# Attention with an adjacency bias ahead of a mixture of experts: the adjacency laid out by keys on the host, and three steps moved

## The chip, the cores and the metric

One core of a Trainium2 chip runs the whole program. The metric is the device time of one execution in microseconds (us), lower is better. The engines are called PE (TensorE), DVE (VectorE), ACT (ScalarE), POOL (GpSimd) and SP (SyncE, which only issues transfers here).

## What is computed

x is (32, 256, 128) and adj is (32, 256, 256): 32 graphs ("batches") of 256 nodes with 128 features. A layer of attention with 8 heads of 16 features comes first, then a mixture of 8 experts of which each node uses 2.

```python
x = x + gnn(_layernorm(x), adj)       # Wq, Wk, Wv, Wo, bo
x = x + ffn(_layernorm(x))            # Wg, bg, W1, b1, W2, b2
# gnn:
scores = einsum('bhqd,bhkd->bhqk', q, k) / sqrt(16) + log(adjacency + 1e-06)[:, None]
out = einsum('bhqk,bhkd->bhqd', softmax(scores), v)
# ffn: the 2 highest of 8 gate scores, softmax over the 2, relu hidden layer of 512
```

All is fp32 at the outside. The kernel takes exp of the scores alone and multiplies it by (adj + 1e-06), which is the same as adding the logarithm ahead of exp.

## The kernel before, in words

Two stages follow each other. The **attention stage** loops over 32 batches, written as a software pipeline: the body of batch b does eight steps m = 0 to 7, and in each step every engine does a piece of attention for batch b and a piece of other work for batches b-3 to b+4. The order on each engine is written out by hand, and engines wait for one another by counting semaphores. Between the first and last bodies two batches form one turn of a hardware loop. The **expert stage** loops over 136 tiles of 128 rows. It isn't changed.

A batch has 8 groups: a half of the queries (128) and 2 heads. For group m + 2 PE makes scores for 2 heads (L930, in bf16 with q and k split in three parts stacked along the depth) into psS; DVE takes the maximum over keys (L750); ACT makes exp (L611, two instructions). For group m PE transposes the exp (four, L939) into psT, so that keys lie on the partitions; DVE multiplies psT by the adjacency (L785) into pT; and PE multiplies values by pT (L954) into psO, for two groups at once, a step or more later. psS and psT have two buffers each and pT four.

Other work in body b, by step:

- **Adjacency** (b+1 and b+2): SP loads adj_in with queries on the partitions (L427, for b+2). In step 6 PE transposes it in four blocks into psQ (L1032, for b+1), and ACT copies it with epsilon added into adjT (L673). DVE waits for that copy (s_a) at its first product of the batch.
- **Front** (b+3 and b+2): DVE takes mean and variance of x in steps 1 and 3 (L798, L810); POOL makes the reciprocal root and shift (L548 to L551) and the residual with its bias (L555); ACT normalises (L660, step 5). In step 0 PE transposes the result (L978) and ACT copies it as xT (L625). In **step 1** PE multiplies queries' and keys' weights by xT (L985, four matmul instructions in fp32) into psQ, ACT copies psQ in fp32 (L637), and in step 2 in bf16 (L644). POOL splits off the two remaining bf16 parts by three subtractions of 512 elements (L563 to L565). SP stores the parts (L431) and loads them back in another shape in six transfers (L441).
- **Rear** (b-1): ACT copies psO to o_sb (L619, step 0), PE transposes it (L992, step 2) into psR, DVE takes the reciprocals of the sums (L805, after its product of step 2) and divides (L760 into `on`, ahead of its product of step 3). PE transposes `on` (L1012, step 3), ACT copies onT (L647), PE multiplies by Wo and adds x (L1021, L1022, steps 4 and 5), ACT copies the sum to x1 (L654), and DVE takes mean and variance (L770, L827, step 6), from which POOL makes the factors (L571 to L574).
- **Gate and routing** (b-2, b-3): ACT normalises rows (L631, step 1), PE transposes them (L1000, step 2), ACT copies (L640), PE makes gate scores (L1006, step 3), DVE finds the two highest (L766, L817), compares their numbers with the expert numbers 0 to 7 in iota_e (L820, one-hot rows, step 5), PE counts (L1043, L1048), DVE makes positions (L834, L839) and one plus the exp of the gap (L776, den2, step 7). In step 0 of the next body it sums the positions over the experts (L755, fp32), and after its product it casts them to integers (L793). POOL adds 512 to the row numbers (L537), waits for the cast and scatters the rows to DRAM with four indirect transfers (L542), which its own cores prepare.

psX, psQ and psR are shared by several of these steps, so a writer waits until the last reader has ended; PE's product into psQ waits for ACT's copy of the adjacency (s_a) and the adjacency's transposes for the bf16 copy (s_qk). Where an engine waits, all that is behind it on the same engine waits too. POOL's order in a body is: scatter b-3, front factors and residual b+3, subtractions b+2, rear factors b-1. SP's order is: load x (b+4), load adjacency, store and load parts, write x1 out, and in some bodies load a piece of the experts' weights.

## Time and profile before

| | us |
|---|---|
| median of 3 runs | 808.41 (807.8 to 808.79) |
| the profiled execution | 807.96 |
| its span | 806.2 |
| PE busy in it | 708.1 (88%) |
| DVE busy | 594.3 (74%) |
| ACT busy | 592.4 (73%) |
| POOL busy | 569.4 (71%) |

The span is the time from the first to the last recorded instruction; 1.8 us of the execution lie around it. Shares are means over both stages. The attention stage takes somewhat over 500 us, the expert stage some 300. PE's busy time is modelled and its matmuls are pipelined, so 88% isn't 88% of its peak.

### The profile page before, as it was taken

To read this page: it belongs to the slowest core of one execution; us is meant where nothing else is said; L and a number is where in the kernel's file an instruction comes from. 1 tells how busy PE (TensorE), PEld (TensorE's weight loads), DVE (VectorE), ACT (ScalarE), POOL (GpSimd) and SP (SyncE) were. 2 spreads that over 40 slices of the span, in tenths; PEclk is the share of its full clock that TensorE was granted. 3 is DMA by queue.
4 is the path that set the end of the run, shared out by engine and by line. 5 is a ranking of instruction groups with operands and counts; after the bars stand their busy time and mean duration, and the time that the engine had idled before them with its cause. 6 is when DMAs were issued, how large, how long until landed. Compare 5 with 4: busy or idle time off the path is not lost.

```text
span 806.2 us, 29397 instructions
## 1 busy us (share of the span) xinstructions
PE 708.1 (88%) x7313; PEld 619.1 (77%) x7314; DVE 594.3 (74%) x1915; ACT 592.4 (73%) x1571; POOL 569.4 (71%) x707
## 2 busy tenths in 40 slices
PE   3599989989899899898998996399999999999994
PEld 1477777777777777777777774299999999999993
DVE  1478998989989999899998995366666555565552
ACT  3468888888888888888888884277777777677762
POOL 5635777877778777777787745376878778778685
PEclk9989999999999999999999997599999999999997
DMA  2956746455464564544645551244445444444453
GB/s 69 209 146 159 207 119 161 113 141 153 117 151 123 135 159 114 144 133 122 170 102 151 162 152 41 70 58 68 66 61 70 64 64 68 63 68 65 62 69 30
DMA packets 109764, 88.68 MB, mean 110 GB/s; under 512 B 12440, under 2 KB 99104, under 8 KB 109728
## 3 DMA queue, kind: packets, MB, share of 16 engines
q1 hardware_dynamic: 85056, 68.95, 33.0%
q0 software_dynamic: 24096, 19.03, 17.0%
q8 instruction: 17, 0.28, 0.1%
q10 hardware_dynamic: 576, 0.27, 0.1%
q14 instruction: 19, 0.16, 0.1%
HBM read 51.87 MB, written 36.32 MB: 109 GB/s over the span
## 4 chain that ended last, share of the span: by engine, by line
PE 57%; DVE 13%; issue 12%; DMA 6%; ACT 5%; POOL 3%; DVEq 2%; POOLq 1%; SPq 1%; ACTq 0%
PE psO L954 8%; PE psS L1086 7%; PE psT L1086 6%; PE psR L1098 6%; PE psQ L1098 6%; PE psT L939 5%; DVE pT L785 5%; PE psQ L985 4%; PE psS L930 4%; DMA out<-yw,xr 4%; ACT ex L611 3%; PE psR L992 2%; DVE onehot L820 2%; PE psR L1021 2%; PE psR L1012 2%
## 5 line engine op out<-in xcount | busy, mean ns | idle before, releaser
L591 POOL DMA_INDIRECT out<-yw,xr x136 | 211.7, 1557 | 76.7 <-DVE yw L904 39.6
L611 ACT ACTIVATE ex<-psS,nmax 128x256 f32<-128x256 f32 x512 | 214.5, 471 | 63.2 <-DVE nmax L750 52.7
L750 DVE TENSOR_REDUCE nmax<-psS 128x2 f32<-128x512 f32 x256 | 174.8, 683 | 53.3 <-PE psS L930 53.0
L542 POOL DMA_INDIRECT routed_rows<-rows,posi x128 | 127.1, 993 | 74.7 <-DVE posi L793 42.8
L785 DVE TENSOR_TENSOR pT<-psT,adjT 128x512 f32<-128x512 f32 x256 | 173.3, 677 | 0.6 <-PE psT L939 0.6
L939 PE MATMUL psT<-ident,ex 128*128 128x128 f32 x1024 | 155.8, 274 | 0.0
L892 DVE TENSOR_SCALAR hT<-psT,b1T 128x128 f32<-128x128 f32 x272 | 82.9, 346 | 97.0 <-PE psT L1086 96.2
L939 PEld LDWEIGHTS psT<-ident,ex 128*128 128x128 f32 x1024 | 121.4, 142 | 3.7
L930 PE MATMUL psS<-kp,qp 96*128 96x256 bf16 x512 | 99.7, 276 | 13.1 <-DMA kp<-qk_parts 11.7
L702 ACT ACTIVATE hT<-psS,b1T 128x128 f32<-128x128 f32 x272 | 83.7, 358 | 14.6 <-issue 12.2
L954 PE MATMUL psO<-pT,vaug 128*32 128x128 f32 x2048 | 82.9, 280 | 11.5 <-DVE pT L785 11.5
L1086 PE MATMUL psS<-xrT,w1s 128*128 128x128 f32 x544 | 86.9, 283 | 1.5
L712 ACT ACTIVATE w1s<-w1T 128x512 f32 x136 | 85.7, 630 | 0.0
L1086 PE MATMUL psT<-xrT,w1s 128*128 128x128 f32 x544 | 83.9, 277 | 0.0
L1086 PEld LDWEIGHTS psS<-xrT,w1s 128*128 128x128 f32 x544 | 72.2, 193 | 6.4 <-ACT hT L702 3.4
L954 PEld LDWEIGHTS psO<-pT,vaug 128*32 128x32 f32 x2048 | 48.4, 109 | 35.5 <-DVE pT L785 24.4
L1086 PEld LDWEIGHTS psT<-xrT,w1s 128*128 128x128 f32 x544 | 72.6, 194 | 0.0
L1098 PE MATMUL psR<-w2T,hT 128*128 x544 | 72.0, 275 | 0.4 <-issue 0.4
L1098 PE MATMUL psQ<-w2T,hT 128*128 x544 | 71.9, 275 | 0.0
L1098 PEld LDWEIGHTS psR<-w2T,hT 128*128 128x128 f32 x544 | 66.2, 192 | 0.6 <-issue 0.6
L1098 PEld LDWEIGHTS psQ<-w2T,hT 128*128 128x128 f32 x544 | 66.4, 193 | 0.0
L930 PEld LDWEIGHTS psS<-kp,qp 96*128 96x128 bf16 x512 | 48.3, 100 | 22.1 <-DMA kp<-qk_parts 12.7
(139 smaller groups left out, 1209.3 us busy)
## 6 DMA issues: line engine op xcount, KB each, us to landing
qk_parts<-parts SPq DMA_DIRECT2D x32, 384.0 KB, 2.7
xr<-routed_rows SPq DMA_DIRECT2D x136, 65.0 KB, 1.9
adj_in<-in_adj SPq DMA_DIRECT2D x32, 256.0 KB, 3.4
qp<-qk_parts SPq DMA_DIRECT2D x32, 192.0 KB
kp<-qk_parts SPq DMA_DIRECT2D x32, 192.0 KB
xin<-in_x SPq DMA_DIRECT2D x32, 128.0 KB, 3.2
qp<-qk_parts SPq DMA_DIRECT2D x32, 128.0 KB
kp<-qk_parts SPq DMA_DIRECT2D x32, 128.0 KB
```

The costliest lines, as they stand in the source:

```text
L542: g.indirect_dma_start(xs, bass.IndirectOffsetOnAxis(ap=posi[:, q, k:k + 1], axis=0), rows[:, q, c, s, :], None).then_inc(s_sc[q], DMA)
L591: g.indirect_dma_start(out, bass.IndirectOffsetOnAxis(ap=xr[:, v, D:D + 1].bitcast(U32), axis=0), yw[:, v, :], None, compute_op=ALU.add).t ...
L611: ins = s.activation(ex[:, m % 2, j * N:(j + 1) * N], psS[:, m % 2, j * N:(j + 1) * N], ACT.Exp, bias=nmax[:, m % 4, j:j + 1])
L702: ins = s.activation(hT[:, w, c * P:(c + 1) * P], psS[:, w, c * P:(c + 1) * P], ACT.Relu, bias=b1T[:, ds(e * FC + c, 1)])
L712: s.activation(w1s[:, w, :], w1T[:, ds(e * F, F)], ACT.Copy).then_inc(f_w1, 1)
L750: v.tensor_reduce(nmax[:, (m + 2) % 4, :], psS[:, m % 2, :].rearrange("p (j k) -> p j k", j=2), AX.X, ALU.max, negate=True).then_inc(s_max, 1)
L785: v.tensor_tensor(pT[:, m % 4, :].rearrange("p (j c q) -> p j c q", j=2, c=NC), psT[:, m % 2, :].rearrange("p (j c q) -> p j c q", j=2, c=NC),
L930: ins = t_.matmul(psS[:, m % 2, j * N:(j + 1) * N], qp[:, q, h0 + j, qc * P:(qc + 1) * P], kp[:, q, h0 + j, :], start=True, stop=True)
L939: ins = t_.transpose(psT[:, m % 2, k * P:(k + 1) * P], ex[:, m % 2, k * P:(k + 1) * P], ident[:, :])
L954: ins = t_.matmul(psO[r:r + VW, col:col + P], vaug[:, q, c, h0 + j, :], pT[:, (2 * g + j // 2) % 4, at:at + P], start=(c == 0), stop=(c == ...
L1086: ins = t_.matmul(h, w1s[:, w, c * P:(c + 1) * P], xrT[:, w, :], start=True, stop=True)
L1098: ins = t_.matmul(ps[:, 0:D], hT[:, w, c * P:(c + 1) * P], w2T[:, ds(e * (FC * D) + c * D, D)], start=(c == 0), stop=(c == FC - 1))
```

## The change

- The host hands over the adjacency as adj_t: for each batch 128 rows (a key within its half) of 512 numbers, ordered by half of the queries, half of the keys, query. It is loaded as it is (2 KB in a row in each partition), one batch ahead instead of two, after SP has seen that DVE has done all products of the batch before. PE's four transposes, ACT's copy, the buffer adjT and two semaphores go.
- DVE's product becomes one instruction that adds epsilon to the adjacency in SBUF and multiplies by psT in PSUM.
- The expert numbers are made at the very start and copied once by DVE into a corner of psX (PSUM), where L820 reads them.
- The sum over the one-hot rows is written as integers at once, after the product of step 0; posf and the cast go.
- PE: the query/key product moves from step 1 to step 2, the transposes of o_sb from step 2 to step 1. ACT: the fp32 copy of q and k moves to step 2, behind the copy of x2T, the bf16 copy to step 3, behind the copy of onT. DVE: the reciprocal moves ahead of the product of step 2, the division behind it.

```diff
@@ -420,12 +416,15 @@
                     small_weights()
+                if has(b, 1, NB):
+
+                    _, q = use(i, par, 1)
+                    ge_apart(sp, s_mul, GR * b)
+                    src = adj_t[b + 1] if isinstance(b, int) else adj_t[ds(b + 1, 1)].rearrange("o p k -> (o p) k")
+                    sp.dma_start(adj_in[:, q, :], src).then_inc(s_adjin[q], DMA)
                 if has(b, 2, NB):
 
                     h, q = use(i, par, 2)
-                    ge_apart(sp, s_ap, b + 1)
-                    sp.dma_start(chunks(adj_in[:, q, :]), batch_of(adj_v, b + 2)).then_inc(s_adjin[q], DMA)
-
                     ge_apart(sp, s_parts, b + 3)
...
@@ -493,6 +492,8 @@
                                  base=0, pattern=[[-1, P]], channel_multiplier=1))
+            link.count(g.iota(iota_e[:, :], pattern=[[1, E]], base=0, channel_multiplier=0,
+                              allow_small_or_imprecise_dtypes=True))
             link.count(g.memset(neg_half[:, :], -0.5))
...
@@ -631,20 +632,20 @@
                         ins.then_inc(s_x2, 1)
-                    if m == 1 and has(b, 2, NB):
-                        act.wait_ge(s_qkp, b + 3)
-                        ge(act, s_parts, b + 2)
-                        s.activation(qk[:, :], psQ[:, :], ACT.Copy).then_inc(s_qf, 1)
                     if m == 2 and has(b, -2, NB):
                         act.wait_ge(s_x2tp, b - 1)
                         s.activation(x2T[:, :], psX[:, 0:N], ACT.Copy).then_inc(s_x2t, 1)
                     if m == 2 and has(b, 2, NB):
+                        act.wait_ge(s_qkp, b + 3)
+                        ge(act, s_parts, b + 2)
+                        s.activation(qk[:, :], psQ[:, :], ACT.Copy).then_inc(s_qf, 1)
+                    if m == 3 and has(b, -1, NB):
+                        act.wait_ge(s_ontp, b)
+                        s.activation(onT[:, :], psR[:, 0:N], ACT.Copy).then_inc(s_ont, 1)
+                    if m == 3 and has(b, 2, NB):
                         h, q = use(i, par, 2)
                         ge(act, s_store[q], DMA * h)
                         s.activation(part_of(q, 0), halves(psQ), ACT.Copy).then_inc(s_qk, 1)
-                    if m == 3 and has(b, -1, NB):
-                        act.wait_ge(s_ontp, b)
-                        s.activation(onT[:, :], psR[:, 0:N], ACT.Copy).then_inc(s_ont, 1)
                     if m == 4 and has(b, -2, NB):
...
@@ -666,12 +667,6 @@
                         ins.then_inc(s_gexp, 1)
-                    if m == 6 and has(b, 1, NB):
-                        _, q = use(i, par, 1)
-                        act.wait_ge(s_ap, b + 2)
-                        ge(act, s_mul, GR * b)
-                        s.activation(adjT[:, q, :, :], psQ[:, :].rearrange("p (c k) -> p c k", c=NC),
-                                     ACT.Identity, bias=adj_eps[:, 0:1]).then_inc(s_a, 1)
                     if m == 7 and has(b, 1, NB):
...
@@ -729,6 +724,7 @@
                 dve.wait_ge(s_wt, 1)
+                v.tensor_copy(psX[:, N:N + E], iota_e[:, :]).then_inc(s_wts, 1)
                 v.tensor_scalar(*by_depth(0), float(HD) ** -0.5, None, ALU.mult).then_inc(s_wts, 1)
...
@@ -752,14 +748,12 @@
                         link.after()
-                        link.count(v.tensor_reduce(posf[:, :, :], possel[:, :, :, :], AX.X, ALU.add))
                         link.count(v.tensor_tensor(rows[:, qe, :, 1, D + 1:D + 2], rows[:, qe, :, 0, D + 1:D + 2],
                                                    egap[:, :].unsqueeze(2), ALU.mult))
-                    if m == 3 and tail:
-                        link.after()
-                        v.tensor_tensor(on[:, :].rearrange("p (k d) -> p k d", d=HD),
-                                        psR[:, :].rearrange("p (k w) -> p k w", w=VW)[:, :, 0:HD],
-                                        rec[:, :].unsqueeze(2).broadcast_to([P, 16, HD]), ALU.mult).then_inc(s_on, 1)
+                    if m == 2 and tail:
+                        dve.wait_ge(s_otp, b)
+                        link.count(v.reciprocal(rec[:, :].unsqueeze(2),
+                                                psR[:, :].rearrange("p (k w) -> p k w", w=VW)[:, :, HD:HD + 1]))
                     if m == 4 and last:
...
@@ -779,18 +773,22 @@
                         if m == 0:
-                            dve.wait_ge(s_a, b + 1)
+                            h0, q0 = use(i, par, 0)
+                            ge_apart(dve, s_adjin[q0], DMA * (h0 + 1))
                         dve.wait_ge(s_t, G + 1)
                         ge(dve, s_av, G - 3 if m % 2 else G - 2)
-                        v.tensor_tensor(pT[:, m % 4, :].rearrange("p (j c q) -> p j c q", j=2, c=NC),
-                                        psT[:, m % 2, :].rearrange("p (j c q) -> p j c q", j=2, c=NC),
-                                        adjT[:, par, :, qc * P:(qc + 1) * P].unsqueeze(1)
-                                        .broadcast_to([P, 2, NC, P]), ALU.mult).then_inc(s_mul, 1)
+                        v.scalar_tensor_tensor(out=pT[:, m % 4, :].rearrange("p (j k) -> p j k", j=2),
+                                               in0=adj_in[:, par, qc * N:(qc + 1) * N].unsqueeze(1)
+                                               .broadcast_to([P, 2, N]), scalar=ADJ_EPS,
+                                               in1=psT[:, m % 2, :].rearrange("p (j k) -> p j k", j=2),
+                                               op0=ALU.add, op1=ALU.mult).then_inc(s_mul, 1)
 
                     if m == 0 and end:
                         link.after()
                         dve.wait_ge(s_x2c, b - 2)
-                        v.tensor_copy(posi[:, qe, :], posf[:, :, :].rearrange("p c s -> p (c s)")).then_inc(s_pos, 1)
+                        with nc.allow_low_precision(reason="row numbers below 2**17: sums of one term and zeros"):
+                            v.tensor_reduce(posi[:, qe, :].rearrange("p (c s) -> p c s", c=NC), possel[:, :, :, :],
+                                            AX.X, ALU.add).then_inc(s_pos, 1)
                     if m == 1 and front:
...
@@ -801,9 +799,10 @@
                     if m == 2 and tail:
-                        dve.wait_ge(s_otp, b)
-                        link.count(v.reciprocal(rec[:, :].unsqueeze(2),
-                                                psR[:, :].rearrange("p (k w) -> p k w", w=VW)[:, :, HD:HD + 1]))
+                        link.after_apart()
+                        v.tensor_tensor(on[:, :].rearrange("p (k d) -> p k d", d=HD),
+                                        psR[:, :].rearrange("p (k w) -> p k w", w=VW)[:, :, 0:HD],
+                                        rec[:, :].unsqueeze(2).broadcast_to([P, 16, HD]), ALU.mult).then_inc(s_on, 1)
                     if m == 3 and front:
...
@@ -818,7 +817,7 @@
                         v.tensor_tensor(
-                            onehot[:, :, :, :], iota_e[:, :].unsqueeze(1).unsqueeze(1).broadcast_to([P, NC, SLOTS, E]),
+                            onehot[:, :, :, :], psX[:, N:N + E].unsqueeze(1).unsqueeze(1).broadcast_to([P, NC, SLOTS, E]),
                             topi[:, :, 0:SLOTS].unsqueeze(3).broadcast_to([P, NC, SLOTS, E]),
...
@@ -917,7 +916,7 @@
             t_.transpose(psX[:, 0:E], wg_raw[:, :], ident[0:E, 0:E]).then_inc(s_wt, 1)
-            pe.wait_ge(s_wts, 4)
+            pe.wait_ge(s_wts, 5)
 
...
@@ -977,14 +976,14 @@
                         ins.then_inc(s_xTp, 1)
-                    if m == 1 and has(b, 2, NB):
+                    if m == 2 and has(b, 2, NB):
                         _, q = use(i, par, 2)
                         pe.wait_ge(s_xT, b + 3)
-                        ge(pe, s_a, b + 1)
+                        ge(pe, s_qk, b + 2)
                         for k in range(2):
                             ins = t_.matmul(psQ[:, k * N:(k + 1) * N], wT[:, k, :], xT[:, q, :], start=True, stop=True)
                         ins.then_inc(s_qkp, 1)
-                    if m == 2 and has(b, -1, NB):
+                    if m == 1 and has(b, -1, NB):
                         pe.wait_ge(s_o, b)
...
@@ -1023,15 +1022,6 @@
                             ins.then_inc(s_y, 1)
-                    if m == 6 and has(b, 1, NB):
-                        h, q = use(i, par, 1)
-                        pe.wait_ge(s_adjin[q], DMA * (h + 1))
-                        ge(pe, s_qk, b + 3 if has(b, 2, NB) else b + 2)
-                        for c in range(NC):
-                            for c0 in range(NC):
-                                ins = t_.transpose(psQ[:, c * N + c0 * P:c * N + (c0 + 1) * P],
-                                                   adj_in[:, q, c0 * N + c * P:c0 * N + (c + 1) * P], ident[:, :])
-                        ins.then_inc(s_ap, 1)
                     if m == 6 and has(b, -2, NB):
...
@@ -1114,7 +1104,10 @@
     FC = F // P
-    return {**inputs, "ffn_W1t": W1.transpose(2, 0, 1).reshape(P, E * F),
+    adj = np.asarray(inputs["adj"])
+    B, N, _ = adj.shape
+    adj_t = adj.reshape(B, N // P, P, N // P, P).transpose(0, 4, 1, 3, 2).reshape(B, P, -1)
+    return {**inputs, "adj_t": adj_t, "ffn_W1t": W1.transpose(2, 0, 1).reshape(P, E * F),
             "ffn_b1t": b1.reshape(E * FC, P).transpose(1, 0),
```

## Rows read from the trace of the kernel before

**Rows 1.** Table of stretches: stretch, length, busy us of each engine, clock, DMA

```profile
200.00:300.00 100.00, 90.72 (x1071) 74.96 (x1069) 91.08 (x287) 85.57 (x222) 75.34 (x116) 1.00 0.52 134
500.00:806.00 306.00, 274.56 (x2332) 264.50 (x2332) 171.54 (x587) 196.28 (x550) 221.15 (x149) 0.95 0.45 63
```

**Rows 2.** Timeline of PE: first scores of batches 2, 30 and 31 (start, length)

```profile
56.72 0.38 PE L930 MATMUL psS<-kp,qp 96*128 96x256 bf16 x2
...
461.79 0.38 PE L930 MATMUL psS<-kp,qp 96*128 96x256 bf16 x2
...
474.69 0.38 PE L930 MATMUL psS<-kp,qp 96*128 96x256 bf16 x2
```

**Rows 3.** Timeline of PE in a steady batch; idle before and releaser in brackets

```profile
265.55 1.13 PE L985 MATMUL psQ<-xT,wT 128*128 128x256 f32 x4 [0.69 <-ACT xT L625]
266.52 0.38 PE L930 MATMUL psS<-kp,qp 96*128 96x256 bf16 x2
```

**Rows 4.** Timeline of ACT in the same batch

```profile
263.90 0.60 ACT L619 ACTIVATE o_sb<-psO 128x512 f32<-128x512 f32 x1 [0.36 <-PE psO L954]
...
265.11 0.39 ACT L625 ACTIVATE xT<-psX 128x256 f32<-128x256 f32 x1
...
269.04 0.59 ACT L644 ACTIVATE parts<-psQ 128x512 bf16<-128x512 f32 x1
```

**Rows 5.** Timeline of DVE over the end of one batch and the start of the next

```profile
254.03 0.26 DVE L805 RECIPROCAL rec<-psR 128x16 f32<-128x16 f32 x1 [0.31 <-PE psR L992]
...
259.33 0.68 DVE L820 TENSOR_TENSOR onehot<-iota_e,topi 128x32 bf16<-128x32 f32 x1
...
262.40 0.15 DVE L776 TENSOR_SCALAR den<-egap 128x2 f32<-128x2 f32 x1
...
263.06 0.17 DVE L839 TENSOR_TENSOR possel<-onehot,posn 128x32 f32<-128x32 bf16 x1
...
264.58 0.15 DVE L793 CAST posi<-posf 128x4 uint32<-128x4 f32 x1
...
266.94 0.69 DVE L750 TENSOR_REDUCE nmax<-psS 128x2 f32<-128x512 f32 x1 [0.63 <-PE psS L930]
```

**Rows 6.** Timeline of POOL over the same stretch

```profile
256.53 0.22 POOL L548 TENSOR_SCALAR var_e<-mv 128x2 f32<-128x2 f32 x1 [0.59 <-DVE mv L810]
...
258.80 1.16 POOL L563 TENSOR_TENSOR rest<-qk,parts 128x512 f32<-128x512 f32 x1
...
261.15 1.16 POOL L565 TENSOR_TENSOR parts<-rest,parts 128x512 bf16<-128x512 f32 x1
...
265.57 1.08 POOL L542 DMA_INDIRECT routed_rows<-rows,posi  x1 [1.25 <-DVE posi L793]
```

**Rows 7.** Timeline of POOL where DVE had been done for long

```profile
82.45 0.22 POOL L548 TENSOR_SCALAR var_e<-mv 128x2 f32<-128x2 f32 x1 [0.34 <-DVE mv L810]
...
501.75 1.08 POOL L542 DMA_INDIRECT routed_rows<-rows,posi  x1 [0.32 <-POOL rows L537]
```

**Rows 8.** View by source line: lengths in ns, least/median/most, first and last start

```profile
L820 DVE TENSOR_TENSOR onehot<-iota_e,topi x32: 180/676/685, 71.0 to 505.4; 128x32 bf16<-128x32 f32 x32
...
L904 DVE TENSOR_SCALAR yw<-yb,xr x136: 285/287/628, 525.4 to 795.2; 128x128 f32<-128x128 f32 x136
```

**Rows 9.** Groups by shape: count, busy us, mean ns of one, idle before

```profile
L785 DVE TENSOR_TENSOR pT<-psT,adjT 128x512 f32<-128x512 f32 x256 | 173.3, 677 | 0.6 <-PE psT L939 0.6
...
L673 ACT ACTIVATE adjT<-psQ,adj_eps 128x512 f32<-128x512 f32 x32 | 21.9, 685 | 1.2 <-PE psQ L1032 1.2
L1032 PE MATMUL psQ<-ident,adj_in 128*128 128x128 f32 x128 | 21.9, 296 | 0.0
...
L869 DVE SCALAR_TENSOR_TENSOR tab_row<-ta,tb 1x136 int32<-1x136 f32 x1 | 0.3, 289 | 0.0
```

**Rows 10.** Timeline of SP's queue in the same batch

```profile
255.45 0.38 SPq L427 DMA_DIRECT2D adj_in<-in_adj  x1
```

**Rows 11.** The page, transfers: size of each, us from issue to landing

```profile
adj_in<-in_adj SPq DMA_DIRECT2D x32, 256.0 KB, 3.4
```

13 lines of the change are left out of this document (4 added, 9 removed).

## The prediction, made before the changed kernel was timed

> **What bounds it now.** First the table of stretches [rows 1]: between 200 and 300 us PE is busy 90.7 us, DVE 91.1, ACT 85.6, POOL 75.3, at the full clock; from 500 us on the expert stage runs, which the change doesn't touch. So all of a gain lies in the attention stage. Its pace: the first scores of batch 2 start at 56.72 and those of batch 30 at 461.79 [rows 2], so 28 batches take 14.47 us each; the next takes 12.90, when the front work for later batches has ended.
>
> No engine is full, so the second look is for what stands between them. PE's timeline [rows 3]: the query/key product (L985) waits 0.69 us for ACT's copy of xT, and the scores queued behind it start only at 266.52. ACT finishes xT at 265.50 [rows 4]. On DVE [rows 5] the maximum at 266.94 waits 0.63 us for exactly those scores, and the reciprocal 0.31 for the transposes of o, which also stand behind the product. With 91.1 of 100 us busy, DVE does 13.2 us of work in 14.47, and 1.3 us of waits. POOL [rows 6] waits 1.25 us for DVE's row numbers before its first scatter, 0.59 for the variances. Where it need not wait, these gaps are 0.32 and 0.34 [rows 7].
>
> **The one-hot comparison** (L820) is the odd row: 180 ns at best, 676 in the median [rows 8]. At 259.33 it ends at 260.01, and POOL's subtraction from 258.80 ends at 259.96 [rows 5, 6]. So a DVE instruction with both inputs in SBUF stood still until POOL's large one had ended, and another such pair may do the same. This decides my sum below.
>
> **The change, part by part**, for one steady batch.
> 1. Adjacency transposes and copy go. PE loses four matmuls (128 in all are 21.9 us busy, less some overlap: 0.5 us a batch) and ACT its 685 ns copy [rows 9]. ACT has 14 us in 100 idle already, so its part counts only as shorter queues. DVE's first product of a batch now waits for the adjacency's transfer. SP issues that at 255.45, some 8 us ahead of the batch [rows 10], and it lands in 3.4 us [rows 11]. Its new condition, that the products of the batch before are done, has been true for long by then, so it costs 0, and SP still issues as many transfers in the same places. Were that cover gone, DVE would stand for a landing, up to 3.4 us. The first batch's load comes one round of SP later, but still a round ahead of its product, so 0 there too.
> 2. The product becomes an add and multiply in one instruction. No row shows that shape with one PSUM source. The plain product takes 677 ns for 512 elements, the combined form 289 ns for 136 elements in one partition [rows 9]: 388 ns for 376 elements more, one element per 1.03 ns, the same pace for both. I take 677, so 0; the bounds are -10 ns and +533 ns (one more cycle per element at that pace). The Trainium skill's Vector Engine (DVE) Microarchitecture Reference (Points that are easy to get wrong) says that this form runs at half rate with two SBUF sources that aren't bf16. The L869 row has just that, fp32 and both in SBUF, and doesn't show half rate; here one source is in PSUM as well. By that rule, stretched to this operand, the time would be the slower rival's below.
> 3. Expert numbers in PSUM: L820 keeps one SBUF input and falls from 676 to about 180 ns, 0.50 us off DVE. The bounds are 0 and 0.50. The one copy that fills PSUM costs about 0.15 us once, at the start, ahead of the weights.
> 4. The sum over the one-hot rows is written as integers at once: the cast at 264.58 (0.15 us, overlapping its neighbours) goes, the sum moves into its place behind the product. DVE wins 0.07 (bounds 0 and 0.15); POOL gets its numbers no later.
> 5. The query/key product moves from step 1 to step 2 and the transposes of o take its place. Their input is there when ACT's copy of o has ended, at 263.90 + 0.60 = 264.50 [rows 4], and PE reaches them at about 264.7, so PE no longer stands 0.69 us, the scores come at about 265.3 instead of 266.52, and DVE's waits of 0.63 and 0.31 have no cause. Behind the product now stand only the transposes of the second norm's rows; their copy on ACT, the product's copies and DVE's gate follow 0.1 to 0.3 us tighter. The bf16 copy of q and k moves to step 3 of ACT, from 269.04 [rows 4] to about 270.5 in the old time; POOL needs it at 258.80 + 14.47 = 273.3, so 0, with over 2 us of cover.
> 6. The normalised rows of the attention output move ahead on DVE (reciprocal before the product of step 2, the division after it): the same work, 0.3 to 0.6 us earlier for PE's transposes.
>
> **The sum.** DVE: 13.2 - 0.50 - 0.07 = 12.6 us of work; PE: 13.1 - 0.5 = 12.6. Going round the chain with these durations I find 12.8 to 13.0, small waits included. Now POOL, which was slack and loses nothing: 14.47 - (1.25 - 0.32) - (0.59 - 0.34) = 13.29 us at its own pace [rows 6, 7]. And a ring appears. DVE's product of one-hot and positions (L839) has two SBUF inputs. It starts at 263.06, 0.75 us after POOL's last subtraction ended (261.15 + 1.16 = 262.31) [rows 5, 6]. If DVE comes round faster than POOL, it starts inside that subtraction and must stand till its end. The ring from there: 0.05 to get free; 1.50 from L839's end (263.23) to the cast's end (264.73), less 0.07; 0.84 to the first scatter at 265.57; from there to the last subtraction's end 262.31 + 14.47 - 265.57 = 11.21, less the 0.25 of needless wait. Sum 13.28, which is POOL's own pace too. With small losses on both sides I take 13.4: 28 x 1.07 = 30.0 us. The two last batches have no subtractions; they lose PE's and ACT's adjacency work, between 0 and 1.2 us together, I take 1.0. The start: 0.5 gained by the transposes at half clock, 0.15 lost. Together 31.4 of the profiled execution's 807.96 us (its span 806.2 and 1.8 around it), 776.6; the median of the runs shown is 0.45 above that execution, so **777 us**. Its own range is 771 to 784 (13.2 to 13.65 a batch).
>
> **Rivals.**
> A. *A second place to stand.* The small one-input operation den2 (L776, start 262.40 [rows 5]) comes 0.09 us after POOL's last subtraction. Shifted, it falls into it or into the gap of 0.07 before it. Against its standing: it has one input. For it: L904, a tensor_scalar with one fp32 tile in SBUF, takes 285 ns at best but up to 628 [rows 8] beside POOL's scatters. It stands 0.66 us ahead of L839, so the ring grows by that to 13.94, with losses 14.0: 28 x 0.47 + 1.35 = 14.5 less, 794 us. The Trainium skill's page SBUF — State Buffer (Who interferes with whom) says a tensor_scalar can use both ports and then excludes GpSimd and is excluded. By that rule it is this case.
> B. *No ring, and POOL's gap shrinks further*, so the chain of DVE and PE sets 12.9 to 13.1: 28 x 1.5 = 42, 766 us. For it: their work is 12.6. Against: POOL's count of its own waits.
> C. *Slower: the combined instruction costs an extra cycle per element.* Place: L785, eight a batch, all on DVE. Price 8 x 0.533 = 4.3 us; DVE becomes 16.9 us, 2.4 more than now over 32 batches: 885 us. It decides from 677 + (14.47 - 12.6) / 8 = 0.91 us an instruction. Against it: the pace of L869.
> D. *No change:* the comparison still stands behind POOL with one SBUF input and the new order opens another hole of 0.6 us (ACT's norm copy before PE's gate product), so the period stays at 14.4: 806 us. Against: L785 itself has one input in SBUF and keeps its 0.68 us beside all of POOL's work, so it is unlikely.
>
> **How the numbers follow.** Forecast 0.62, A 0.18, B 0.11, C 0.05, D 0.04. What runs of this kernel can tell from no change is about 0.2%, 1.6 us. The range takes in the forecast, A and B with their bounds: 766 to 798; C and D stay out. Faster by more than 0.2%: 0.92; same 0.03; slower 0.05.
>
> **What would show it.** L1032 and L673 gone; L785 a SCALAR_TENSOR_TENSOR near 677 ns (0.9 or more: C); L820 near 180 ns in every batch, and in its place L839 (forecast) or L776 (A) with durations of 300 to 1100 ns; PE without its wait before L985 and DVE without the 0.63 and 0.31; POOL's share up from 75% to about 81% in the steady stretch, its first scatter's gap down toward 0.8 or less and its variance gap at 0.34; the distance between first scores of successive batches at 13.2 to 13.65. A distance under 13.1 makes the ring wrong; one above 14.2 with no long small operation on DVE means a wait that I have overlooked, most likely PE on ACT in steps 2 and 3, or the loads of q and k, which start behind POOL's last subtraction.

## The result and the profile after

| | before | after |
|---|---|---|
| median of the runs of one chip, us | 808.6 (807.8 to 808.82) | 782.07 (780.5 to 783.18) |
| ratio, 95% interval | | 0.9673 (0.9658 to 0.9687) |
| span of the profiled execution, us | 806.2 | 779.3 |
| mean clock of TensorE, as a share | 0.971 | 0.976 |

The kernel is faster by 26.5 us. The forecast said 777, and 771 to 784 as its own range, so the total lies inside. The way there is not the forecast's: the ring that sets the pace (a chain of work and waits that closes on itself once a batch) runs over another instruction than the one named.

First, where the time went. The timeline of PE after, the first scores of batches 2, 30 and 31 (start, length):

```profile
53.95 0.38 PE L929 MATMUL psS<-kp,qp 96*128 96x256 bf16 x2
...
436.47 0.39 PE L929 MATMUL psS<-kp,qp 96*128 96x256 bf16 x2
...
449.40 0.39 PE L929 MATMUL psS<-kp,qp 96*128 96x256 bf16 x2 [0.61 <-DMA kp<-qk_parts]
```

Against [rows 2] the 28 batches now take (436.47 - 53.95) / 28 = 13.66 us each instead of 14.47, which is 22.6 us. What lies ahead of batch 2 shrank by 56.72 - 53.95 = 2.77. From batch 30 to 31 nothing changed (12.93 for 12.90). The rest of the difference of the two spans, 26.9, lies between there and the expert stage: 1.6. So the steady stretch gave less than forecast (22.6 for 30.0), and start and end gave more (4.3 for 1.35).

The table of stretches after (stretch, length, busy us of each engine in the order PE, PEld, DVE, ACT, POOL, clock, DMA share, GB/s):

```profile
200.00:300.00 100.00, 92.26 (x1114) 75.74 (x1117) 95.96 (x304) 83.32 (x228) 80.45 (x127) 1.00 0.57 149
...
500.00:779.00 279.00, 264.12 (x2266) 255.54 (x2264) 161.88 (x536) 188.89 (x530) 210.48 (x136) 0.99 0.49 63
```

DVE is busy 96.0 of 100 us [rows 1 has 91.1]. It looks like the bound, and is not. The groups by shape (count, busy us, mean ns of one, idle before) and the view by source line (lengths in ns: least, median, most; first and last start) show what the 96 us are made of:

```profile
L780 DVE SCALAR_TENSOR_TENSOR pT<-adj_in,psT 128x512 f32<-128x512 f32 x256 | 170.8, 667 | 0.7 <-PE psT L938 0.6
...
L770 DVE TENSOR_SCALAR den<-egap 128x2 f32<-128x2 f32 x32 | 21.8, 681 | 0.0
```

```profile
L770 DVE TENSOR_SCALAR den<-egap x32: 156/804/992, 70.2 to 479.5; 128x2 f32<-128x2 f32 x32
...
L819 DVE TENSOR_TENSOR onehot<-psX,topi x32: 182/184/191, 67.1 to 478.5; 128x32 bf16<-128x32 f32 x32
...
L838 DVE TENSOR_TENSOR possel<-onehot,posn x32: 176/178/192, 70.9 to 479.8; 128x32 f32<-128x32 bf16 x32
```

The one-hot comparison is cured in every batch, 184 ns where it had 676 [rows 8]. The product with positions (L838), on which the forecast put the new wait, never stands (to stand means here: to be on DVE, counted as busy, without getting on). The addition for den2 (L770), two elements in each partition, now takes 804 ns in the median where it can do it in 156. About 0.65 us (804 - 156 ns) in each 13.7 of "busy" DVE is thus standing still; its work is 13.69 x 0.96 - 0.65 = 12.5 us, as forecast (12.6). Now the timelines of one steady batch, DVE first (start, length, idle before and its releaser in brackets), and POOL:

```profile
254.13 0.69 DVE L746 TENSOR_REDUCE nmax<-psS 128x2 f32<-128x512 f32 x1 [0.35 <-PE psS L929]
...
258.56 0.18 DVE L819 TENSOR_TENSOR onehot<-psX,topi 128x32 bf16<-128x32 f32 x1
...
261.34 0.82 DVE L770 TENSOR_SCALAR den<-egap 128x2 f32<-128x2 f32 x1
262.08 0.67 DVE L780 SCALAR_TENSOR_TENSOR pT<-adj_in,psT 128x512 f32<-128x512 f32 x1
262.67 0.18 DVE L838 TENSOR_TENSOR possel<-onehot,posn 128x32 f32<-128x32 bf16 x1
...
264.11 0.17 DVE L790 TENSOR_REDUCE posi<-possel 128x4 uint32<-128x32 f32 x1
```

```profile
251.40 1.08 POOL L543 DMA_INDIRECT routed_rows<-rows,posi  x1 [0.96 <-DVE posi L790]
...
256.32 0.24 POOL L549 TENSOR_SCALAR var_e<-mv 128x2 f32<-128x2 f32 x1
...
258.62 1.17 POOL L564 TENSOR_TENSOR rest<-qk,parts 128x512 f32<-128x512 f32 x1
...
260.98 1.16 POOL L566 TENSOR_TENSOR parts<-rest,parts 128x512 bf16<-128x512 f32 x1
...
265.09 1.08 POOL L543 DMA_INDIRECT routed_rows<-rows,posi  x1 [1.17 <-DVE posi L790]
```

POOL's last subtraction runs from 260.98 to 262.14. The den2 addition starts inside it, at 261.34, and ends at 262.16, 0.02 later: it stood for the whole rest of it. In the other steady batches of this trace it ends 0.01 to 0.03 us behind that subtraction too. Behind it DVE does the product, the selected positions and the rest, and has the row numbers at 264.11 + 0.17 = 264.28. POOL's scatter starts on them at 265.09. From one scatter to the end of the last subtraction is 262.14 - 251.40 = 10.74. The ring closes: 0.02 + (264.28 - 262.16 = 2.12) + 0.81 + 10.74 = **13.69 us**, the distance of the two scatters. That the terms add up shows only that the chain is closed; that it sets the pace is what the runs below try.

On PE the wait ahead of the query/key product [rows 3] is gone. A new one has come, behind the den2 addition:

```profile
252.53 1.13 PE L984 MATMUL psQ<-xT,wT 128*128 128x256 f32 x4
...
262.81 0.64 PE L953 MATMUL psO<-pT,vaug 128*32 128x128 f32 x16 [0.99 <-DVE pT L780]
```

### The profile page after: what moved, and what is told of

Read it like the earlier page. It is cut to its first block, busy times and chain, and to the rows that moved or that the text cites. A ratio compares the mean times of both kernels' runs of the same rounds, so it can differ in the third digit from the quotient of the medians.

```text
span 779.3 us, 29017 instructions
## 1 busy us (share of the span) xinstructions
PE 687.7 (88%) x7185; PEld 599.8 (77%) x7186; DVE 589.5 (76%) x1884; ACT 563.6 (72%) x1539; POOL 570.4 (73%) x707
## 4 chain that ended last, share of the span: by engine, by line
PE 49%; DMA 13%; DVE 13%; issue 11%; POOL 8%; SPq 3%; POOLq 1%; DVEq 1%; ACT 1%; ACTq 0%
PE psS L1076 6%; PE psT L938 6%; PE psO L953 6%; PE psT L1076 5%; PE psR L1088 5%; PE psQ L1088 5%; DMA out<-yw,xr 5%; PE psS L929 4%; DVE pT L780 4%; DMA kp<-qk_parts 3%; PE psQ L984 3%; DVE nmax L746 3%; DMA qk_parts<-parts 2%; DVE den L770 2%; SPq L440 2%
## 5 line engine op out<-in xcount | busy, mean ns | idle before, releaser
L780 DVE SCALAR_TENSOR_TENSOR pT<-adj_in,psT 128x512 f32<-128x512 f32 x256 | 170.8, 667 | 0.7 <-PE psT L938 0.6
L929 PEld LDWEIGHTS psS<-kp,qp 96*128 96x128 bf16 x512 | 42.5, 99 | 29.8 <-DMA kp<-qk_parts 15.8
```

Source lines behind the costliest of these rows:

```text
L780: v.scalar_tensor_tensor(out=pT[:, m % 4, :].rearrange("p (j k) -> p j k", j=2), in0=adj_in[:, par, qc * N:(qc + 1) * N].unsqueeze(1) .bro ...
L929: ins = t_.matmul(psS[:, m % 2, j * N:(j + 1) * N], qp[:, q, h0 + j, qc * P:(qc + 1) * P], kp[:, q, h0 + j, :], start=True, stop=True)
```

## The experiments

The theory after the result: **the pace is the ring over den2**, and behind it stand, in this order, the same ring over the product with positions, POOL's own pace (13.29 by my count), and DVE's and PE's chain. The rival: DVE is simply full (96%), its order costs this, and den2's length is a symptom. Besides, each part of the change had to be weighed by itself. All ratios are against the kernel before, on the same chip. "Period" is the distance between the starts of ACT's copy of o (o_sb) in successive steady batches.

### Den2 made one element wide

```diff
-v.tensor_scalar(den2[:, :], egap[:, :], 1.0, None, ALU.add)
+for c in range(NC):
+    v.tensor_scalar(den2[:, c:c + 1], egap[:, c:c + 1], 1.0, None, ALU.add)
```

> The changed kernel with den2 made by two instructions of one element per partition instead of one of two. Ring theory (den2 stands until POOL's third subtraction ends, and POOL's next scatter waits for what DVE does after it): if a one-element form does not stand, the standing moves to the next pair with two SBUF inputs, the product of one-hot and positions, 0.6 us later, so the ring shortens by about 0.5 us a batch, from 13.7 to 13.2; 28 batches x 0.5 = 14 us less, about 768 us against 782. Rival 1 (the 0.8 us of den2 is covered, DVE's and PE's own work sets 13.7): no change or 0.1 us a batch more, 782 to 785. Rival 2 (the one-element form stands too): den2's first half shows 0.8 us, 782 to 785.

Measured: 778.26 us (776.74 to 780.35), ratio 0.9622 (0.96 to 0.9644). One batch on DVE and on POOL, and the groups by shape:

```profile
248.83 0.20 DVE L771 TENSOR_SCALAR den<-egap 128x1 f32<-128x1 f32 x2
```

```profile
248.51 1.16 POOL L566 TENSOR_TENSOR parts<-rest,parts 128x512 bf16<-128x512 f32 x1
```

```profile
L839 DVE TENSOR_TENSOR possel<-onehot,posn 128x32 f32<-128x32 bf16 x32 | 9.9, 308 | 0.1
L771 DVE TENSOR_SCALAR den<-egap 128x1 f32<-128x1 f32 x64 | 6.5, 143 | 0.0
```

The same additions on the same data, begun inside the subtraction as before (248.83, where it runs from 248.51 to 249.67), take 143 ns each when they are one element wide. So the 804 ns were standing, not work, and the rival falls in so far. The product with positions now stands now and then, as the theory had it. But the gain is 3.8 us where 14 were expected, and the period is irregular, 13.1 to 14.0, near 13.45 in the mean (one batch of 16.45 left out, in which PE waits 2.05 us for the loads of q and k; the next kernel has one of 15.76). A new wait shows in the list of PE's waits between 120 and 420 us (engine, line, what it waited for: us in total, times, longest), where the changed kernel had one case of 0.5:

```profile
PE psS L930 <- DMA kp<-qk_parts: 9.9, 19, 0.9
PE psO L954 <- DVE pT L781: 7.2, 28, 0.6
```

The first of the two lines is the loads of q and k. Their store starts behind POOL's last subtraction.

### Positions in PSUM as well

On top of the one before, the positions go into psQ, free at that time, so that the product of one-hot and positions has only one input in SBUF:

```diff
-v.tensor_tensor(posn[:, :, :], psR[...], base[...], ALU.add)
+v.tensor_tensor(psQ[:, 0:NC * E].rearrange(...), psR[...], base[...], ALU.add)
...
-    posn[:, :, :].unsqueeze(2).broadcast_to([P, NC, SLOTS, E]),
+    psQ[:, 0:NC * E].rearrange("p (c e) -> p c e", c=NC).unsqueeze(2)
+    .broadcast_to([P, NC, SLOTS, E]),
```

> As the one before, and the positions lie in PSUM (in psQ, idle then), so the product of one-hot and positions has one SBUF input. Ring theory: nothing on DVE stands behind POOL any more; the period is the longest of POOL's own pace (13.67 less what its gaps can shrink, about 0.5 to 0.8, so 12.9 to 13.2) and DVE's work (about 12.8): 12.9 to 13.2, 761 to 769 us. Rival (engine work sets the pace): 782 to 785.

Measured: 777.05 us (776.21 to 778.63), ratio 0.961 (0.9588 to 0.9631). A miss by 8 us and more. Nothing stands on DVE any more (143 and 179 ns), yet the period is about 13.5. The timelines of DVE and of POOL tell whose it is:

```profile
209.73 0.18 DVE L791 TENSOR_REDUCE posi<-possel 128x4 uint32<-128x32 f32 x1
```

```profile
210.25 0.24 POOL L538 TENSOR_SCALAR rows<-rows 128x4 int32<-128x4 int32 x1
211.34 1.08 POOL L543 DMA_INDIRECT routed_rows<-rows,posi  x1 [0.85 <-POOL rows L538]
...
224.97 1.08 POOL L543 DMA_INDIRECT routed_rows<-rows,posi  x1 [0.91 <-POOL rows L538]
...
238.34 1.08 POOL L543 DMA_INDIRECT routed_rows<-rows,posi  x1 [0.85 <-POOL rows L538]
```

The row numbers were ready at 209.91, 1.4 us before the scatter. POOL waited for nobody and still sat idle 0.85 to 0.91 us ahead of it. Scatter to scatter is 13.63 and 13.37: POOL's **own** pace is 13.5, not 13.29. I had taken 0.32 for that gap, from the one place in the trace of before where POOL looked free [rows 7]. That place is one of the last batches: no subtraction precedes the scatter there, and the body lies outside the hardware loop. In the loop, the addition of every other body has a further 0.24 us without a releaser ahead of it, and the one between (210.25 above) has none, which is most of the difference between the two distances.

### The third subtraction cut to a few elements

```diff
-g.tensor_tensor(part_of(q, 2), halves(rest), part_of(q, 1), ...
+g.tensor_tensor(part_of(q, 2)[:, :, 0:4], halves(rest)[:, :, 0:4], part_of(q, 1)[:, :, 0:4], ...
```

> The changed kernel with POOL's third subtraction cut from 512 to 8 elements a partition; the third bf16 part of q and k is left out but for those (it is zero, set once at the start, some 2 us). POOL's last large instruction then ends some 1.1 us before den2 comes. Ring theory: den2 falls to 0.15 us, the period to what DVE and PE need, 12.7 to 13.0; 28 x 0.8 = 22 us less, 757 to 765 with the 2 us at the start. Rival (engine work sets the pace): den2 may fall, the period stays at 13.7, 782 to 785.

This kernel leaves out the third bf16 part of q and k but for 8 elements in each partition. Measured: 762.05 us (759.88 to 766.1), ratio 0.9419 (0.9392 to 0.9446), period 13.04, constant. Rows of the stretch and the group of den2:

```profile
200.00:300.00 100.00, 95.76 (x1161) 78.86 (x1163) 95.69 (x315) 87.53 (x239) 76.62 (x130) 1.00 0.59 151
```

```profile
L771 DVE TENSOR_SCALAR den<-egap 128x2 f32<-128x2 f32 x32 | 5.1, 161 | 0.0
```

Here den2 is still two elements wide and takes 161 ns. Without the big subtraction beside it, it doesn't stand. This is also the floor of DVE and PE: with POOL out of the way they do 13.04 us, both busy nearly 96%. The prediction's "12.8 to 13.0" for this chain was 0.04 too low at its top. This run alone doesn't tell den2's ring from POOL's own pace, since it takes 1.1 us of work off POOL as well.

### The expert numbers back in SBUF

```diff
-psX[:, N:N + E].unsqueeze(1).unsqueeze(1).broadcast_to([P, NC, SLOTS, E]),
+iota_e[:, :].unsqueeze(1).unsqueeze(1).broadcast_to([P, NC, SLOTS, E]),
```

> The changed kernel with the expert numbers read from SBUF again. Ring theory: the comparison stands behind POOL again (it comes at the start of POOL's first subtraction, 258.56 against 258.62), up to 0.5 to 1.1 us, and den2 then comes 0.5 us later, still inside the third subtraction, and stands for less; most of the price is paid out of den2's standing: 13.7 to 13.8 a batch, 782 to 786 us. Rival (each stand adds its own time): plus 0.5 us a batch or more, 796 us or above.

Measured: 781.77 us (781.36 to 782.44), ratio 0.9672 (0.9652 to 0.9692), the same as the changed kernel. The groups:

```profile
L770 DVE TENSOR_SCALAR den<-egap 128x2 f32<-128x2 f32 x32 | 21.5, 671 | 0.0
...
L819 DVE TENSOR_TENSOR onehot<-iota_e,topi 128x32 bf16<-128x32 f32 x32 | 7.5, 235 | 0.1
```

The time came as expected, but not by the path expected, on which the comparison stands in every batch and den2 stands for less. With two SBUF inputs again, the comparison takes 0.18 to 0.19 us in all the steady batches, as with the numbers in PSUM: in this order it starts 0.02 to 0.05 us ahead of POOL's first subtraction. The 235 ns of the mean come from a few batches at the start and the end of the stage (up to 1.15 us), and den2's steady 0.8 us is unchanged. The period is 13.70 in both. In this order of steps the numbers in PSUM are worth nothing.

### POOL's index addition a body earlier

In the kernel with both operations freed, the addition (L538) that stands between POOL's norm work and its first scatter is made one round earlier, ahead of the subtractions:

```diff
-index = rows[:, q, :, :, D].bitcast(I32)
-link(g.tensor_scalar(index, index, float(2 * N), None, ALU.add))
...
+if has(b, -2, NB):
+    h, q = use(i, par, -2)
+    ge_apart(pool, s_sc[q], DMA * NC * SLOTS * h)
+    index = rows[:, q, :, :, D].bitcast(I32)
+    link.count(g.tensor_scalar(index, index, float(2 * N), None, ALU.add))
```

> The kernel e2_both_free with POOL's addition of 512 to the row numbers taken out of the place right ahead of the scatters and done a body earlier, behind the residual. In e2 POOL never waited for DVE: it took 13.5 us a batch by itself, of which 0.85 to 0.91 lay between that addition and the first scatter. POOL's-own-pace theory: that gap falls by 0.3 to 0.6, the period to 13.0 to 13.2, which is near DVE's 13.04; 766 to 770 us against 777. Rival (the gap belongs to the first scatter itself, whatever stands ahead of it): no change, 775 to 778.

Measured: 775.99 us (775.22 to 776.83), ratio 0.9594 (0.9578 to 0.961). A miss by 6 us. The period alternates between 13.09 and 13.8: every other batch PE waits for the loads of q and k, as this line of its timeline shows:

```profile
242.85 0.39 PE L936 MATMUL psS<-kp,qp 96*128 96x256 bf16 x2 [0.99 <-DMA kp<-qk_parts]
```

The rival's number (775 to 778) fits, but not its cause: in the fast batches the scatter starts 0.59 us after the arithmetic ahead of it and 0.82 after DVE's row numbers, so POOL's gap did shrink. Where the loads are in time, the batch runs at the 13.09 of DVE and PE. So a third limit lies between POOL's pace and theirs: subtractions, store, load, scores.

### The parts one at a time, on the kernel before

**The moved steps alone** (query/key product behind step 2, transposes of o ahead of it, the copies and the division with them; adjacency and numbers as before):

```diff
-if m == 1 and has(b, 2, NB):
+if m == 2 and has(b, 2, NB):
...
-if m == 2 and has(b, -1, NB):
+if m == 1 and has(b, -1, NB):
```

> The kernel before with the moved steps alone: query/key product and o's transposes on PE, the three copies on ACT, reciprocal and division on DVE. Theory that the order filled PE's hole: DVE's waits of 0.63 and 0.31 us go and its own chain would allow 13.6; den2 and the one-hot product behind POOL keep it at 13.7 to 14.0: 786 to 794 us. Rival (the moved order is worth something only once PE and ACT have lost the adjacency): within 3 us of 807.6.

Measured: 786.96 us (784.09 to 787.3), ratio 0.9734 (0.9718 to 0.9751), period 13.77. The groups:

```profile
L784 DVE TENSOR_TENSOR pT<-psT,adjT 128x512 f32<-128x512 f32 x256 | 171.6, 670 | 0.2 <-PE psT L939 0.2
L775 DVE TENSOR_SCALAR den<-egap 128x2 f32<-128x2 f32 x32 | 19.5, 608 | 0.0
L820 DVE TENSOR_TENSOR onehot<-iota_e,topi 128x32 bf16<-128x32 f32 x32 | 7.6, 238 | 0.1
```

The moved steps alone bring 21.9 us against the kernel before on the same chip, of the 26.5 of the whole change. They also shift the comparison out of POOL's subtraction (238 ns) and den2 into it (608 ns). Against this run, the kernel of the section on the expert numbers back in SBUF has the adjacency's part and the dropped cast on top of the moves: ratio 0.9672 against 0.9734, with intervals that don't meet, so these two together are worth some 5 us there (period 13.70 against 13.77, the rest outside the steady stretch).

**The adjacency part alone**, with everything that the diff has of it (host layout, load, product with the added epsilon; no transposes on PE, no copy on ACT):

```diff
-    v.tensor_tensor(pT[...], psT[...], adjT[...], ALU.mult)
+    v.scalar_tensor_tensor(out=pT[...], in0=adj_in[...], scalar=ADJ_EPS,
+                           in1=psT[...], op0=ALU.add, op1=ALU.mult)
```

> The kernel before with the adjacency's part alone (host layout, no transposes, no copy, epsilon added in the product). PE loses 0.5 and ACT 0.68 us a batch, but both lie in steps 6 where DVE is the full one, and PE still waits 0.69 us for xT. Theory that DVE's chain sets the pace: 0 to 0.3 us a batch, 799 to 808. Rival (PE's work counts wherever it lies): 0.5 a batch, 793 or less.

Measured: 813.01 us (809.1 to 821.16), ratio 1.0061 (1.0029 to 1.0092), periods of 14.50 and 14.58 in turn. 799 to 808 was expected. So it gains nothing; its median is 4.1 us above that of the kernel before on the same chip (808.89). The ten runs differ with TensorE's granted clock: the four from 809.1 to 810.01 us have 0.971 to 0.972, the six from 812.88 to 821.16 have 0.958 to 0.968, and the 13 of the kernel before 0.971 to 0.975. The profiled execution, one of the four, has a span of 808.1, 1.9 above that of before, and of that 1.6 in one batch of 16.12; there the granted clock is 0.82 to 0.84 between 190 and 200 us, with 1.00 on either side, and the query/key product takes 1.94 us instead of 1.13. PE's timeline has that product, and the reason why nothing is gained in the other batches:

```profile
193.01 1.94 PE L983 MATMUL psQ<-xT,wT 128*128 128x256 f32 x4 [0.69 <-ACT xT L627]
...
264.94 0.65 PE L952 MATMUL psO<-pT,vaug 128*32 128x128 f32 x16 [0.83 <-DVE pT L782]
...
267.38 0.91 PE L983 MATMUL psQ<-xT,wT 128*128 128x256 f32 x3 [0.77 <-ACT xT L627]
```

PE's busy share between 200 and 300 us falls from 90.72 [rows 1] to 87.59, and ACT's from 85.57 to 80.86. That is the work foreseen, 0.45 us a batch on PE and 0.68 on ACT. But the wait for xT stays, 0.77 or 0.69 in turn where it was 0.69 [rows 3], and PE waits 0.83 for DVE's product ahead of L952.

**The expert numbers in PSUM alone** (the L819 line of the changed kernel, with its one copy at the start):

```diff
-onehot[:, :, :, :], iota_e[:, :].unsqueeze(1).unsqueeze(1).broadcast_to([P, NC, SLOTS, E]),
+onehot[:, :, :, :], psX[:, N:N + E].unsqueeze(1).unsqueeze(1).broadcast_to([P, NC, SLOTS, E]),
```

> The kernel before with the expert numbers in PSUM alone. Lock theory: the comparison falls from 676 to 184 ns, but all behind it comes 0.5 us earlier, and den2, which came 0.09 us after POOL's third subtraction had ended, now comes 0.4 inside it and stands for about 0.4: den2 shows about 0.55 us, and nearly nothing is won: 804 to 808 us. Rival (0.5 us a batch is won): 793 to 795.

Measured: 803.34 us (802.9 to 805.38), ratio 0.9942 (0.9926 to 0.9959), period 14.30.

```profile
L779 DVE TENSOR_SCALAR den<-egap 128x2 f32<-128x2 f32 x32 | 7.3, 228 | 0.0
L823 DVE TENSOR_TENSOR onehot<-psX,topi 128x32 bf16<-128x32 f32 x32 | 5.8, 181 | 0.1
```

In the old order the cure of the comparison takes 0.40 us off it in the mean (585 ns down to 181) and wins 0.21 of a batch, for 5.5 us in all, where nearly nothing was expected. Of the rest 0.07 shows as standing of den2 (228 ns for 156), which now starts 0.2 us inside the subtraction, and not 0.4 as expected. Where the remainder went no row here shows; PE's wait ahead of the query/key product is 0.69 us as before.

Side by side, from the starts of ACT's copy of o:

| kernel | steady period | batches 0 to 2 | last three batches |
|---|---|---|---|
| before | 14.51 | 27.91 | 39.31 |
| adjacency alone | 14.54 | 27.87 | 39.13 |
| numbers alone | 14.30 | 27.72 | 39.30 |
| moves alone | 13.77 | 25.40 | 37.48 |
| after | 13.70 | 25.45 | 37.70 |

The moves gave nine tenths of the steady gain, 0.74 of 0.81 us, and nearly all of what start and end gave.

### POOL's order, for what is left

The residual sum with the bias (0.73 us of POOL, ahead of the subtractions at 257.93 in the changed kernel) is put behind them, in the changed kernel, with nothing else touched:

```diff
-g.tensor_tensor(chunks(x1[...]), chunks(xin[...]), bo_bc[...], ALU.add)
...
+g.tensor_tensor(chunks(x1[...]), chunks(xin[...]), bo_bc[...], ALU.add)
```

> The changed kernel with POOL's residual (0.72 us) moved from ahead of the three subtractions to behind them; nothing left out. Ring theory: from the first scatter to the end of the third subtraction it is 10.0 instead of 10.74 us, so den2 no longer stands (0.15 to 0.3 us) and the ring alone would allow 13.0. But POOL's own work is unchanged, and where it never waited (e1, e2) it took 13.4 to 13.5 a batch: so 13.4 to 13.5, 774 to 778 us. Rival (only the ring counts, the 13.5 of e1 and e2 came from the late loads of q and k): 13.05 to 13.2, 764 to 768.

Measured: 774.59 us (773.77 to 775.72), ratio 0.959 (0.9574 to 0.9607), periods of 13.31 and 13.60. Den2 falls to 492 ns in the mean; it still ends with the subtraction, but the row numbers are ready 1.16 us and more ahead of the scatter, so its standing costs nothing here. The subtractions, and with them the store of q and k, come 0.73 us earlier in POOL's round, with no work saved. The mean period, 13.46, is POOL's own pace again. So two edits that have nothing in common, one on DVE (den2 in two) and one on POOL's order, each take den2's ring off, and both end at POOL's own pace of 13.46 to 13.5.

With the index addition a body earlier as well (only the order on POOL is touched):

```diff
-link(g.tensor_scalar(index, index, float(2 * N), None, ALU.add))
...
+if has(b, -2, NB):
+    ...
+    link.count(g.tensor_scalar(index, index, float(2 * N), None, ALU.add))
```

> As e9, and the addition of 512 to the row numbers a body earlier as in e5, so that POOL's own pace is about 13.0. Both kinds of limit are then at or below DVE's 13.04: 13.04 to 13.2, 763 to 768 us. If it stays at 13.4 or more, a limit is left that I have not named.

Measured: 772.08 us (770.29 to 773.29), ratio 0.9556 (0.9533 to 0.9579), a miss by 4. The next kernel has the same order on POOL, and its timeline shows why.

With den2 split and the positions in PSUM besides, all four together:

```diff
-v.tensor_scalar(den2[:, :], egap[:, :], 1.0, None, ALU.add)
+for c in range(NC):
+    v.tensor_scalar(den2[:, c:c + 1], egap[:, c:c + 1], 1.0, None, ALU.add)
...
-v.tensor_tensor(posn[:, :, :], psR[...], base[...], ALU.add)
+v.tensor_tensor(psQ[:, 0:NC * E].rearrange(...), psR[...], base[...], ALU.add)
```

> e5 (den2 in two, positions in PSUM, index early) with the residual behind the subtractions. In e5 every other batch took 13.8, PE waiting for the loads of q and k, which start behind the third subtraction. Theory that this was the last ring: the loads come 0.7 us earlier and the period falls to 13.09 in all batches, 764 to 767 us. Rival (the alternation comes from POOL's scatters): 774 to 777.

Measured: 769.88 us (767.77 to 771.79), ratio 0.9526 (0.95 to 0.9552), the best of the kernels that compute everything, 12 us under the changed kernel and about 3 over what was expected. The timelines of POOL and of DVE:

```profile
205.63 1.08 POOL L542 DMA_INDIRECT routed_rows<-rows,posi  x1 [0.59 <-issue]
...
217.84 0.20 POOL L583 TENSOR_TENSOR shift<-shift,minus 128x2 f32<-128x2 f32 x1
219.01 1.08 POOL L542 DMA_INDIRECT routed_rows<-rows,posi  x1 [0.97 <-issue]
...
232.06 1.08 POOL L542 DMA_INDIRECT routed_rows<-rows,posi  x1 [0.59 <-issue]
```

```profile
217.36 0.18 DVE L799 TENSOR_REDUCE posi<-possel 128x4 uint32<-128x32 f32 x1
```

A gap of 0.97 or 0.59, in turn, stands ahead of the first scatter though the index addition no longer precedes it, and "issue" says that no releaser was found. DVE's row numbers are ready at 217.54, 1.47 us ahead of the scatter at 219.01, and 1.0 us or more ahead in the other steady batches. So POOL still waits for nobody, and its own pace is the distance of its scatters, 13.38 and 13.05 in turn, 13.21 in the mean: even here it sets the pace, above the 13.04 of DVE and PE. In the kernel one step back (residual and addition moved, nothing else) the mean period was 13.3, for 13.46 ahead of it; the addition's 0.24 us and the whole gap were expected. PE's wait for q and k is down to 5.1 us between 120 and 420 (10.1 with both operations freed alone), and most batches take 13.1 us, about every second one 13.2 to 13.7.

## Why the prediction came out as it did

The total was within the stated range and the sign right. That the total held is in part luck: den2's ring, which is what came, was priced by the forecast at 794 us, outside its range. A ring shorter than priced (13.66 for 14.0 a batch, 9.5 us) and a start and end worth 3.0 us more brought the time back into it. By its steps:

1. **Adjacency.** The work went as counted, 0.45 us of PE and 0.68 of ACT, and SP's new place costs nothing in the changed kernel. Alone, no time came of it: a ratio of 1.0061. On top of the moves, with the dropped cast, it is worth some 5 us (0.9734 to 0.9672), of which the steady period shows 0.07 a batch, 2 us. The prediction counted these terms in PE's and ACT's work but let neither set the steady pace, rightly, and leaned on them for 1.0 us at the end, wrongly: the last batches gain 1.8 us in the kernel with the moves alone, and 0.2 in this one.
2. **The combined instruction** takes 667 ns against 677 (and 670 with the moves alone), so 0 was right and rival C is out. The rule of the Trainium skill's Vector Engine (DVE) Microarchitecture Reference (Points that are easy to get wrong) is on half rate with two SBUF sources that aren't bf16; this instruction has one source in PSUM, and its 667 ns show no half rate.
3. **Numbers in PSUM**: 676 to 184 ns, as forecast, in every batch. The 0.50 us did not reach the time. In the old order they are worth 0.21 a batch, in the new order 0: there the comparison doesn't meet a subtraction in the steady batches, with its numbers in SBUF either (0.18 us).
4. **The cast** is gone. The sum over the one-hot rows takes 0.17 us and no cast follows it; no run weighed it alone.
5. **The move of the query/key product** did what was said: PE's 0.69 is gone and DVE's maximum of step 2 no longer waits 0.63. A wait of 0.35 at the next maximum stays (254.13 above). With the other moved steps this is the mechanism of the gain, 0.74 of 0.81 us a batch by their own run.
6. **The normalised rows** went with it, as did the transposes of o; the three moves weren't tried apart.
7. **The ring.** Its kind was right: DVE comes round faster than POOL, and a small operation with its place behind POOL's last subtraction stands until that ends. Its place was wrong, and this is the step that failed: the den2 addition, which the forecast let pass because it has one input. That was rival A, to which I gave 0.18. The Trainium skill's page SBUF — State Buffer (Who interferes with whom) says that a tensor_scalar can go through both ports and then excludes GpSimd. The trace agrees: 804 ns beside the subtraction, 161 without it. Advanced Engine Details and Errata (2x-2p Requirements), also of the Trainium skill, wants for the two-port mode the outermost dimension that isn't one even in source and destination, or odd, above one and equal in both; two elements a partition meet that and one does not, and the run with one element has 143 ns. All I had to go by for such an instruction was L904 in the expert stage (up to 628 ns [rows 8]), and I weighed it too low.
8. **The ring's size.** Rival A came to 13.94 before its losses, 14.0 with them; the ring measures 13.69. Of the difference of 0.25, 0.22 lies in one stretch, from the scatter to the last subtraction's end: 10.74 where I had 10.96. POOL's gap ahead of the variance, 0.34 in the forecast, is 0.03 now. [rows 7] has its row under a heading that isn't true of it: DVE had not been done for long there. The trace of before has the variances at

```profile
82.12 0.24 DVE L810 BATCH_NORM_AGGREGATE mv<-stats 128x2 f32<-128x6 f32 x2
```

   so they were ready at 82.36, 0.09 us ahead of POOL's start at 82.45, and the 0.34 was still a wait for DVE and not the least gap. The forecast's ring over L839 was 13.28, and 13.4 with losses; the ring that came is 13.69, and the steady stretch gave 30.0 - 22.6 = 7.4 us less than forecast.
9. **POOL's own pace** was 13.29 by [rows 6, 7] and is 13.5. Both gaps taken from rows of unlike places were wrong, in opposite directions (a gap counts only from a batch with the same neighbours, and only if its releaser was done before it began): the variance's is 0.03 and not 0.34, the first scatter's 0.85 to 0.92 and not 0.32. This didn't change the total, since den2's ring lies above it. It is the reason why curing den2 brought 4 us and not 14. It also rules out rival B for this order of POOL.
10. **Start and end**: 1.35 forecast, 4.3 measured. The term left out is that the moves act on the first and last batches too: with the moves alone, batches 0 to 2 lose 2.5 us and the last three 1.8. Taken from the 7.4 us that the steady stretch fell short, these 3.0 leave 4.4 of the 5 us between 777 and 782; the other 0.6 is that the median lies 1.06 above the profiled execution (781.01), where 0.45 was assumed.

Rival D (another hole on PE, no change) did not come. The limits of this stage, as the runs order them, are: den2's ring 13.7, POOL's own pace 13.5 (13.2 with its residual and index addition moved), the loads of q and k between 13.1 and 13.8 in some batches, DVE's and PE's chain 13.04.

Open: why the adjacency part alone is slower by 0.3 to 0.9%; the slower of its runs have the lower granted clock, but what lowers it there isn't shown. What the gap ahead of the first scatter is made of, and whether it can be hidden, is open too; no run put it elsewhere.

## What to carry to other kernels

When an instruction off its usual length is found beside another engine's big one, list every instruction that can stand behind it, with one input too, and ask which of them the new order brings there: curing the one that stands today moves the standing to the next. A busy share near 100% can be made of standing; compare the median of each group with its least before calling an engine the bound. Work taken from an engine that waits elsewhere in the same round is worth nothing until that wait is gone: here nothing ahead of the moves, and some 5 us behind them (with the cast). A gap on an engine counts as its least only where the row of its releaser shows that it was done before.

## What was not expected of the hardware

A TENSOR_SCALAR of 128x2 fp32 in SBUF stood up to 0.99 us beside a POOL TENSOR_TENSOR of 1.16 us, and two of 128x1 with the same data took 143 ns each (804 in the median against 2 x 143 in the mean). The standing shows inside the instruction's own length, as busy time, and not as a wait.

In the steady batches the first indirect transfer that POOL issues behind arithmetic starts well after it though nothing is waited for: 0.85 to 0.92 us after the index addition, and 0.59 and 0.97 in turn where that addition is moved away; the three behind it follow at 0.30. When DVE's numbers come late, the transfer starts 0.81 to 0.84 us after them. It isn't a constant: in one of the last batches, outside the hardware loop, it was 0.32 behind the same addition [rows 7].
